# Fifth products of gate and up as 64-row pairs beside the even scores of the next image

**Profile.** The page is one execution under the profiler, slowest core; times in us unless marked ns, Lnnn a source line. Parts: engine busy times, 40 slices in busy tenths (PEclk is TensorE's granted clock), DMA queues, the critical chain, the costliest instruction groups (busy, mean ns, idle before and its releaser), DMA issues.

```text
span 251.1 us, 4658 instructions; the slowest of 8 cores (246.0 to 251.1 us)
## 1 busy us (share of the span) xinstructions
PE 234.9 (94%) x1788; PEld 215.4 (86%) x1788; DVE 163.4 (65%) x448; ACT 123.1 (49%) x252; POOL 61.1 (24%) x102
## 2 busy tenths in 40 slices
PE   4898989989979999999999999999999999999994
PEld 1767979969959898998999979989999788999994
DVE  6047998936818875789874457798544566466752
ACT  2034866885556864455667853555666412123200
POOL 7020215003503750060045520610255202000000
PEclk9999998999999999999999999999999999999999
DMA  6999405001170000000122000001220000100001
GB/s 135 301 311 325 158 8 148 9 3 53 34 261 3 0 3 1 3 0 0 55 87 59 4 0 4 0 3 47 78 79 0 3 0 0 44 0 0 3 0 40
DMA packets 7542, 14.19 MB, mean 57 GB/s; under 512 B 1484, under 2 KB 5600, under 8 KB 7392
## 3 DMA queue, kind: packets, MB, share of 16 engines
q1 hardware_dynamic: 7008, 12.89, 16.5%
q0 software_dynamic: 512, 1.00, 1.7%
HBM read 8.89 MB, written 1.00 MB: 39 GB/s over the span
## 4 chain that ended last, share of the span: by engine, by line
PE 76%; DVE 9%; ACT 7%; issue 3%; DMA 3%; POOL 1%; POOLq 0%; DVEq 0%; ACTq 0%
PE ps L502 71%; PE ps L506 4%; DMA once<-in_first 3%; ACT wide L973 2%; PE ps L743 1%; ACT qt_up L964 1%; ACT qt L964 1%; DVE o L1324 1%; DVE rms L1396 1%; DVE rms L1376 1%; DVE stats L1341 1%; POOL rstd L1223 1%; DVE rms L1394 1%; ACT probs L993 1%; ACT rotated L964 1%
## 5 line engine op out<-in xcount | busy, mean ns | idle before, releaser
L502 PE MATMUL ps<-xt,wf 128*128 128x326 f32 x480 | 80.9, 318 | 1.0 <-ACT qt_up L964 0.7
L502 PEld LDWEIGHTS ps<-xt,wf 128*128 128x128 f32 x480 | 72.2, 189 | 1.7 <-ACT qt_up L964 0.9
L502 PE MATMUL ps<-w_down_s,ht 128*128 128x192 f32 (+1 forms) x288 | 50.1, 328 | 1.2 <-DVE o L1324 1.2
L502 PEld LDWEIGHTS ps<-w_down_s,ht 128*128 128x128 f32 (+1 forms) x288 | 44.2, 174 | 4.0 <-DVE o L1324 1.9
L1298 DVE SCALAR_TENSOR_TENSOR once<-once,ps 128x326 f32<-128x326 f32 x48 | 23.6, 493 | 33.0 <-ACT once L981 32.8
L993 ACT ACTIVATE probs<-ps 128x792 f32<-128x792 f32 (+1 forms) x48 | 31.5, 668 | 21.3 <-PE ps L502 21.0
L981 ACT ACTIVATE once<-ps 128x326 f32<-128x326 f32 x48 | 21.3, 443 | 26.2 <-PE ps L502 26.0
L1305 DVE TENSOR_TENSOR ht<-once,ps 128x326 f32<-128x326 f32 x48 | 23.8, 495 | 1.6
L1215 POOL TENSOR_TENSOR probs<-probs,const 128x512 f32<-128x512 f32 x16 | 19.4, 1215 | 13.6 <-ACT probs L993 13.6
L502 PE MATMUL ps<-qt,kt 128*128 128x326 f32 (+2 forms) x72 | 20.7, 290 | 0.5 <-ACT probs L993 0.5
L973 ACT ACTIVATE wide<-h,rstd 128x192 f32<-128x192 f32 (+1 forms) x30 | 14.5, 522 | 11.2 <-POOL rstd L1227 11.2
(11 more groups left out here) (129 smaller groups left out, 370.0 us busy)
## 6 DMA issues: line engine op xcount, KB each, us to landing
ht<-in_w_ffn SPq DMA_DIRECT2D x2, 768.0 KB, 10.0
raw_apart<-in_w_ffn SPq DMA_DIRECT2D x2, 768.0 KB, 13.8
kt<-kt SPq DMA_DIRECT2D x16, 81.5 KB, 2.0
probs<-in_x_cols SPq DMA_DIRECT2D x2, 591.0 KB, 9.3
once<-in_first SPq DMA_DIRECT2D x2, 583.5 KB, 7.5
w_down_s<-in_w_down SPq DMA_DIRECT2D x1, 1152.0 KB, 7.2
probs<-in_w_rows SPq DMA_DIRECT2D x1, 772.0 KB, 8.2
out<-o SPq DMA_DIRECT2D x4, 192.0 KB
```

Of the source, the lines that this page charges most:

```text
L502: return nc.tensor.matmul(dst, lhs, rhs, start=first, stop=last)
```

**Timings so far.**

| what | value |
|---|---|
| time, median of 3 runs | 251.04 us |
| profiled execution: its time, span of the slowest core | 252.86 us, 251.1 us |
| spans of the 8 cores, granted clock | 246.0 to 251.1 us, 0.993 to 1.000 |
| PE busy, weight loads busy | 94%, 86% |
| DVE, ACT, POOL busy | 65%, 49%, 24% |
| chain that ended last, share of PE | 76% (71% in matmuls recorded at L502) |

**Computes.**

```python
h = concat([patches @ W_lin.T + b (with cls), txt])        # (32, 325, 192) tokens
h = h + attention(layernorm(h))      # 12 heads of 16, q and k RMS-normed, rotated; causal softmax
n = layernorm(h)
for e in shared, routed 0..2:        # 4 feed-forward nets, inner width 384 = 3 chunks of 128
    out_e = (silu(n @ gate_e) * (n @ up_e)) @ down_e
h = h + out_shared + combine(top2(sigmoid(n @ router + bias)), out_routed)
```

**Patch.** The product of the last 64 high weight rows with the low activations (the fifth product, whose other 64 rows multiply low with low) becomes, in the units beside an even score, a matmul over 64 rows: the gate's on rows 0 to 63 and the up's on rows 64 to 127, one behind the other in different banks. For that, the weights of up keep their high part in rows 64 to 127 and the low one in rows 0 to 63. The low by low term is left out there. The even scores of these units become pairs over 64 rows as well. Where an even score stands behind a unit, the pair of the following unit is issued there too, as the opening of its accumulations.

```diff
--- before.py
+++ after.py
@@ -572,13 +572,42 @@
                         pe.wait_ge(kt_kept.sem, kt_kept.at(b + 1, 2))
                 else:
                     pe.wait_ge(h_ready.sem, h_ready.at(b, k - 2))
+                inner = [m for m in scores_after(k, 0, b + 1)] if A else []
+                behind = [m for m in scores_after(k, 1, b + 1)] if A else []
+                before = [m for m in scores_after(k - 1, 1, b + 1)] if A and k else []
+                opened = any(m % 2 == 0 for m in before)
+                within, after = (any(m % 2 == 0 for m in at) for at in (inner, behind))
+                whole = ((0, 0), (1, 0), (0, 1), (2, 2))
+                terms = whole if opened or within or after else (*whole, (2, 3))
+                products(k, 0, terms, not opened, not (within or after))
+                if within:
+                    low_pair(k, (True, False))
+                for m in inner:
+                    score(m, b + 1, m % 2 == 0)
+                done = products(k, 1, terms, not (opened or within), not after)
+                if after:
+                    done = low_pair(k, (True, True))
+                done.then_inc(unit_done.sem, 1)
+                if after:
+                    pe.wait_ge(h_ready.sem, h_ready.at(b, k - 1))
+                    low_pair(k + 1, (False, False))
+
+
+            def products(k, half, terms, first, last):
+
+                bank = (GATE, UP)[half][k % 3]
+                for n, (w, x) in enumerate(terms):
+                    done = mm(ps[:, bank, 0:COLS], wf[:, k, half, w, :], xt2[:, x, :], first and n == 0,
+                              last and n == len(terms) - 1)
+                return done
+
+
+            def low_pair(k, ends):
+
                 for half, bank in enumerate((GATE[k % 3], UP[k % 3])):
-                    if half and A:
-                        for m in scores_after(k, 0, b + 1):
-                            score(m, b + 1)
-                    for n, (w, x) in enumerate(((0, 0), (1, 0), (0, 1), (2, 2), (2, 3))):
-                        done = mm(ps[:, bank, 0:COLS], wf[:, k, half, w, :], xt2[:, x, :], n == 0, n == 4)
-                done.then_inc(unit_done.sem, 1)
+                    r = slice(H * half, H * half + H)
+                    done = mm(ps[:, bank, 0:COLS], wf[r, k, half, 2, :], xt2[r, 3, :], not ends[half], ends[half])
+                return done
 
 
             def wait_doubled(p, b):
@@ -588,7 +617,7 @@
                 pe.wait_ge(*q_doubled_at(m, b))
 
 
-            def score(n, b):
+            def score(n, b, paired=False):
 
                 p = n // 2
                 if n:
@@ -598,7 +627,20 @@
                     pe.wait_ge(kt_kept.sem, kt_kept.at(b, GROUPS))
                 if n % 2 == 0:
                     wait_doubled(p, b)
-                score_whole(n, b, 0)
+                if paired:
+                    score_paired(n, b, 0)
+                else:
+                    score_whole(n, b, 0)
+
+
+            def score_paired(n, b, bank):
+
+                for rows, cols, at in ((P, slice(0, COLS), slice(0, COLS)), (COLS2, tile_cols(2), slice(P_LAST, P_MID))):
+                    for j, q in enumerate(q_halves(b)):
+                        r = slice(H * j, H * j + H)
+                        last = mm(ps[0:rows, bank + j, at], kt[r, n // 2, cols.start:cols.start + rows],
+                                  q[r, n // 2, cols], True, True)
+                last.then_inc(score_done.sem, 1)
 
 
             def score_whole(n, b, bank, hide=False):
@@ -798,7 +840,7 @@
                                     qk_turn(n, b2)
                     if A:
                         for m in scores_after(k, 1, i):
-                            score(m, b2)
+                            score(m, b2, F and m % 2 == 0)
                     if not A and k == LONE_ROUTER_UNIT:
                         router(b3)
                 if A:
@@ -1594,7 +1636,10 @@
                 dve.wait_ge(s_ffn_high, j + 1)
                 w, raw_w = split_units(j), raw_part(j)
                 v.tensor_tensor(w[:, :, 1], raw_w[:, :, 0], f32(w[:, :, 0]), ALU.subtract)
-                v.tensor_tensor(w[H:P, :, 2], raw_w[H:P, :, 1], f32(w[H:P, :, 2]), ALU.subtract).then_inc(s_ffn_split, 1)
+                for g, rows in enumerate((slice(H, P), slice(0, H))):
+                    low = w[rows, g:w.shape[1]:2, 2]
+                    last = v.tensor_tensor(low, raw_w[rows, g:w.shape[1]:2, 1], f32(low), ALU.subtract)
+                last.then_inc(s_ffn_split, 1)
 
 
             def start_rotate(b):
```

**Effect.** Change in run time: -0.96%.

The changed kernel takes 249.41 us (median of 11 runs, 248.73 to 250.64) where the kernel before, run beside it, takes 251.78 us. The ratio is 0.9904, with a 95% interval of 0.9883 to 0.9925: faster by 1.9 to 2.9 us. Forecast were 1.4 us, so the gain is larger than forecast.

A forecast was written before the change was run, and what follows sets the result against it. The prediction took TensorE to bound the kernel where the change acts. From 251.0 us it subtracted 6.8 us for pairs and shorter scores and added 5.4 us for switches: about 249.6 us, range 246.6 to 252.8.

The forecast's parts named there:

- TensorE bounds the place: Where the change acts, scores and gate/up products stand back to back on TensorE; ScalarE idles 0.75 and 0.29 us for scores.
- A pair costs one product, so three pairs for six products save 0.45 us in two excursions: Per two even scores, six 128-row products (0.90 us) become three side-by-side 64-row pairs at 0.15 us each.
- the other side that I named: Pair weight loads don't overlap: a pair costs 0.21 us, two excursions save 0.5, pay 0.7; kernel 252.6 us; slower given 0.28.
- Thirty-two switches at 0.15 to 0.2 us: Switches between 128 and 64 rows, two per excursion, with the weight load exposed: 5 to 6 us in all.
- Two paired scores save 0.40 us, and the exponential has 0.06 us of slack: Paired even scores shrink from 0.49 to about 0.29 us each; slack of 0.06 us lies behind the odd score's exponential.
- the 0.49 us that the forecast took as the cost of the score: An even score with its four matmuls takes 0.49 us from its first start to the next product.
- The wait for the gated product ahead of the score is met, and the longer split on VectorE is off the path: The h_ready wait moved ahead of the score concerns a unit some two 1.5 us units earlier; longer weight split costs nothing.
- Eight doubles that all gain: Sixteen even scores of images 1 to 3 form eight doubles, each saving 0.85 us before switches: 6.8 us.

**Why the prediction was right, and where two errors met.**

Direction and range held, and the gain came out larger than forecast: 1.4 us forecast (249.6 us), measured 1.9 to 2.9 us (249.41 against 251.78 us). That the forecast comes so near is in part luck, as two errors in it went opposite ways.

An excursion is the way into the mode of 64 rows and back: a switch, the pairs, a switch. The main cause of the outcome is that two half-row matmuls in different halves of the array run at the same time, started at most 0.01 us apart, so a pair costs one product; and that the even score and the fifth products share one excursion. In the stages of images 2 and 3 this gained 2.60 us over 12 excursions, 0.22 us each. With the scores alone paired those stages gained nothing (50.59 and 50.47 us against 50.56 and 50.49 us), with the products alone paired they lost 0.68 us.

**TensorE bounds the place.** Right: taking work off TensorE shortened both later stages, while ScalarE and VectorE did the same work.

**A pair costs one product, so three pairs for six products save 0.45 us in two excursions.** Right: the pairs' matmuls and weight loads overlap, the next pair starts 0.15 us behind one as the next product does, and the other side that I named, loads that don't, did not come (it would have given 252.6 us).

**Thirty-two switches at 0.15 to 0.2 us.** Right in size. The price was read from another switch, from full columns to 32 columns. With the same matmuls and 12 more excursions the kernel lost 4.55 us in the two stages: 0.19 us a switch.

**Two paired scores save 0.40 us, and the exponential has 0.06 us of slack.** Here the sum was too small; two costs of a whole even score were missed. First, the 0.06 us between the end of the odd score's exponential and the even score's matmul was no slack but a wait just released: the weight load of the score starts 0.05 us after the exponential's end, and its first matmul holds the array 0.24 us instead of 0.15. The forecast left these 0.10 us in the paired score too; they vanish, as the switch and the pairs now stand in the wait. Second, the first product behind the score holds the array 0.23 us instead of 0.15, and these 0.08 us lie behind the 0.49 us that the forecast took as the cost of the score. The period agrees: 3.04 us less fifteen products of 0.15 us and 0.21 us for the odd score leave 0.58 us for an even one.

So pairing an even score saves 0.20 + 0.10 + 0.08 = 0.38 us, not 0.20 us. Three sums from the same few terms meet three measurements of an excursion: scores alone 0.38 - 0.38 = 0.00 us (measured 0.00); products alone, where the whole score keeps the 0.08 us but loses the wait, 0.225 + 0.10 - 0.38 = -0.06 us (measured -0.06); both together 0.225 + 0.38 - 0.38 = 0.22 us (measured 0.22, forecast 0.09). The 0.10 us and 0.08 us are read from the trace, and no run removed the wait by itself; but the products-alone sum, in which the score's own matmuls are unchanged, does not come out without it. Why the product behind the short matmuls of the score is slower is not shown.

**The wait for the gated product ahead of the score is met, and the longer split on VectorE is off the path.** Both wrong, in the stage of image 1; in the later two the wait is met (in the whole changed kernel the profile shows 0.7 us of such waits, all of it in the stage of image 1). In that stage VectorE splits the last weights between two gated products, and the half-row part of it went from 1.85 us to 2.19 us. The pair of the following unit, moved ahead of the even score, waited 0.72 us for the gated product that stands behind the split on VectorE, where the score used to fill the time. The stage got 0.52 us longer: with whole matmuls back in it and only the longer split left it was still 0.23 us longer than before, and the pairs with their early wait added 0.29 us. With the half-row part of the split moved two units later, the stage fell from 29.49 to 28.68 us, 0.29 us below the kernel before.

**Eight doubles that all gain.** The forecast counted the four excursions of image 1 like the others. Even with the half-row split out of the way they give 0.29 us, not 4 x 0.22 us. Most of the rest can be followed: the stage's third even score starts 14.35 us after the stage's start before the change and 14.34 us after it, since it waits 0.47 and 0.46 us for an exponential that stands behind a 1.49 us copy of weights on ScalarE: what the first two excursions gained ends in that wait.

So the gain per excursion was forecast at 0.09 us and was 0.22 us, and the excursions that gain were forecast as 16 and were 12, with 0.52 us lost in the rest. The two misses partly cancel, by luck: 16 x 0.0875 = 1.4 us forecast, 12 x 0.217 - 0.52 = 2.1 us by the stages.

**What to carry to other kernels.**

Half-row pairs are worth their switches only if enough of them share an excursion: at 0.38 us for going there and back, the score pairs alone gained nothing and the product pairs alone lost 0.06 us an excursion, the two together gained 0.22 us. Before moving the start of later work ahead of something else, look in every stage at what it waits for, above all in the one where an engine still does one-time work; what was hidden behind the moved work becomes a wait. Read the cost of an item from the whole period less its other parts, not from its own first start to the next item's, or the slower start of what stands behind it is missed. A start that comes a few hundredths of a microsecond behind its releaser is a wait, not slack.

**What the runs showed of the hardware.**

- A switch between 128-row and 64-row matmuls costs 0.19 us either way (0.34 us between weight loads instead of 0.15 us; 4.55 us for 24 more switches), and no weight load was fetched across one in the excursions shown: the load engine idles 0.16 to 0.20 us before it.
- The weight loads of the two halves start together (both at 130.65), though a load of 128 columns lasts 0.18 us; they don't queue.
- Behind the two 70-column matmuls of a whole score the first product holds the array 0.23 us instead of 0.15 us.
- Doing one VectorE operation of 64 x 768 elements as two of 64 x 384 took it from 0.95 us to 1.12 us at one place and from 1.85 us to 2.19 us at the other. Two units later the same two operations took 2.02 us.
